# Product of the query and key weights over eight PSUM banks, its weights loaded in block pairs, and a value bias spread by a matmul

**Profile.** The page is one execution under the profiler, slowest core; times in us unless marked ns, Lnnn a source line. Parts: engine busy times, 40 slices in busy tenths (PEclk is TensorE's granted clock), DMA queues, the critical chain, the costliest instruction groups (busy, mean ns, idle before and its releaser), DMA issues.

```text
span 340.7 us, 5679 instructions; the slowest of 8 cores (336.4 to 340.7 us)
## 1 busy us (share of the span) xinstructions
PE 301.4 (88%) x2018; PEld 150.7 (44%) x2051; DVE 152.1 (45%) x351; ACT 146.2 (43%) x314; POOL 12.4 (4%) x22
## 2 busy tenths in 40 slices
PE   0748999996999999999999999999999989999920
PEld 0212444442555647445454545544454444555410
DVE  0113343523000102446657866764663676666553
ACT  2322000000232141535757577566755766666662
POOL 0009400000000000000000000000000000000000
PEclk9995999997999999999999999999999999999965
DMA  6999999999800294000000321331131131111113
GB/s 97 316 267 180 154 158 147 165 166 165 139 0 2 39 289 168 3 0 2 0 1 2 123 90 48 114 123 62 63 125 63 62 125 62 64 63 64 64 63 123
DMA packets 15900, 33.75 MB, mean 99 GB/s; under 512 B 3264, under 2 KB 6464, under 8 KB 15872
## 3 DMA queue, kind: packets, MB, share of 16 engines
q1 hardware_dynamic: 8464, 23.34, 21.3%
q0 software_dynamic: 7408, 10.04, 20.4%
HBM read 35.02 MB, written 8.39 MB: 127 GB/s over the span
## 4 chain that ended last, share of the span: by engine, by line
PE 67%; DMA 18%; DVE 4%; issue 3%; SPq 3%; POOL 2%; ACT 2%; DVEq 0%; ACTq 0%; POOLq 0%
PE ps L488 16%; PE ps L532 16%; DMA wqT_sb<-wqT 14%; PE ps L504 12%; PE ps L290 9%; DMA P_sb<-xt 4%; PE ps L329 4%; PE ps L550 2%; PE ps L560 2%; SPq L439 1%; DVE xs_sb L666 1%; PE ps L342 1%; SPq L441 1%; DVE HT_sb L694 1%; PE ps L516 1%
## 5 line engine op out<-in xcount | busy, mean ns | idle before, releaser
L227 PE MATMUL ps<-wv_sb,xT_sb 128*128 128x512 bf16 x251 | 60.0, 396 | 17.1 <-DVE xT_sb L359 16.3
L532 PE MATMUL ps<-V_sb,P_sb 128*128 128x512 bf16 x262 | 62.0, 379 | 0.9 <-issue 0.5
L488 PE MATMUL ps<-xT_sb,Kp_sb 128*128 128x512 bf16 (+3 forms) x312 | 60.6, 346 | 0.5 <-issue 0.2
L227 PEld LDWEIGHTS ps<-wv_sb,xT_sb 128*128 128x128 bf16 x256 | 25.4, 101 | 50.7 <-issue 24.4
L504 PE MATMUL ps<-xT_sb,B_sb 128*128 128x512 bf16 x188 | 43.2, 379 | 0.8 <-DVE xs_sb L666 0.5
L805 ACT ACTIVATE HT_sb<-ps,b1x_sb,w1c_sb 128x128 bf16<-128x128 f32 x80 | 29.7, 460 | 27.8 <-PE ps L544 27.8
L488 PEld LDWEIGHTS ps<-xT_sb,Kp_sb 128*128 128x128 bf16 x320 | 29.2, 98 | 27.1
L430 ACT ACTIVATE B_sb<-ps 128x1024 bf16<-128x1024 f32 x8 | 8.2, 1024 | 76.6 <-PE ps L290 76.6
L532 PEld LDWEIGHTS ps<-V_sb,P_sb 128*128 128x128 bf16 x272 | 25.6, 98 | 29.4 <-issue 0.2
L290 PE MATMUL ps<-wqT_sb,wkT_sb 128*128 128x512 bf16 x124 | 29.9, 395 | 3.6 <-DMA wqT_sb<-wqT 3.3
L364 DVE TENSOR_TENSOR V_sb<-ps,bvb_sb 128x1024 bf16<-128x1024 f32 x16 | 19.2, 1222 | 28.7 <-PE ps L227 27.5
(11 more groups left out here) (98 smaller groups left out, 219.7 us busy)
## 6 DMA issues: line engine op xcount, KB each, us to landing
xs_sb<-x SPq DMA_DIRECT2D x16, 512.0 KB, 4.9
z<-xs_sb SPq DMA_DIRECT2D x16, 512.0 KB, 2.8
Kp_sb<-wv SPq DMA_DIRECT2D x8, 512.0 KB, 10.5
P_sb<-xt SPq DMA_DIRECT2D x8, 256.0 KB, 11.1
xT_sb<-xt POOLq DMA_DIRECT2D x2, 1024.0 KB, 19.6
wkT_sb<-wkT POOLq DMA_DIRECT2D x1, 2048.0 KB, 35.3
wqT_sb<-wqT POOLq DMA_DIRECT2D x1, 2048.0 KB, 47.0
P_sb<-wvT POOLq DMA_DIRECT2D x1, 2048.0 KB, 58.0
```

The costliest lines, as they stand in the source:

```text
L227: return t.matmul(ps[:, k * 1024 + vt * 512:k * 1024 + vt * 512 + 512], xT[:, kc * T + tt * 128:kc * T + tt * 128 + 128], wv[:, kc * D + v ...
L488: ins = t.matmul(ps[:, BASE[k] + s0:BASE[k] + s0 + sw], Kp[:, kc * T + jc * 128:kc * T + jc * 128 + 128], xT[:, kc * T + i0 + s0:kc * T + ...
L532: ins = t.matmul(ps[:, k * 1024 + vt * 512:k * 1024 + vt * 512 + 512], P[:, o:o + 128], V[:, jc * VS + vt * 512:jc * VS + vt * 512 + 512], ...
```

**Starting point.**

| | us |
|---|---|
| median of 3 runs | 342.78 |
| the profiled execution, its own time | 342.3 |
| its span on the slowest core | 340.7 |
| TensorE matmuls busy (share of the span) | 301.4 (88%) |
| VectorE, ScalarE busy | 152.1, 146.2 |
| V's waits for x^T columns loaded by GpSimd's queue (two waits) | 0.9 |
| B's wait for the Wq^T load (one wait) | 4.3 |

**Computes.**

```python
queries = minibatch @ Wq + bq            # minibatch: 8 x 2048 x 1024
keys    = minibatch @ Wk + bk
values  = minibatch @ Wv + bv
logits  = einsum('bik,bjk->bij', queries, keys)
logits  = where(causal, -inf, logits)
probs   = softmax(logits, axis=1) / sqrt(1024)      # over the queries
x = layernorm(x + (x + einsum('bij,bjv->biv', probs, values)))
# per token: 1024 -> 64, relu(s*W1 + b1) . W2 with 16 inner units each, 64 -> 1024
x = layernorm(x + ffn(x))
```

**Change tried.** The bias of V is loaded as one row (1 x 1024, f32) by ScalarE's own DMA queue, cast by VectorE, multiplied by a row of ones on TensorE into PSUM pair 3 and copied to the 128-row tile by ScalarE. The 256 KB load of the spread bias leaves GpSimd's queue. The load of the network's input weights (Win) waits for the first GpSimd load of x^T, and its cast and column sums come later among the V tiles. Wk^T and Wq^T come as eight pairs of blocks. B computes four of its eight row blocks at once, contraction block by contraction block, in all eight PSUM banks, waiting for one pair of weight blocks at a time; then the other four as before. The bias products all stand behind the last four blocks. The pairs used by the first K' tiles and the bias columns are renumbered.

```diff
@@ gpsimd
-            g.dma_start(out=bvb[:, :], in_=bvb_h).then_inc(sBv, 16)
...
-            g.dma_start(out=wkT[:, :].rearrange("p (c o) -> p c o", c=NDC),
-                        in_=wkT_h.rearrange("(c p) o -> p c o", p=128)).then_inc(sWk, 16)
-            g.dma_start(out=wqT[:, :].rearrange("p (c o) -> p c o", c=NDC),
-                        in_=wqT_h.rearrange("(c p) o -> p c o", p=128)).then_inc(sWq, 16)
+            for kc in range(NDC):
+                g.dma_start(out=wkT[:, kc * D:(kc + 1) * D],
+                            in_=wkT_h[kc * 128:(kc + 1) * 128, :]).then_inc(sWk[kc], 16)
+                g.dma_start(out=wqT[:, kc * D:(kc + 1) * D],
+                            in_=wqT_h[kc * 128:(kc + 1) * 128, :]).then_inc(sWq[kc], 16)
@@ tensor
+            t.wait_ge(vSet, 2)
+            t.wait_ge(vBr, 1)
+            for vt in range(2):
+                ins = t.matmul(ps[:, 3 * 1024 + vt * 512:3 * 1024 + vt * 512 + 512],
+                               gTs[M:M + 1, 0:128], bvrh[:, vt * 512:(vt + 1) * 512],
+                               start=True, stop=True)
+            ins.then_inc(pBv, 1)
             for kc in range(6):
...
                 for tt in range(4):
+                    if kc == 0 and tt == 3:
+                        t.wait_ge(aBv, 1)
...
-                if tt == 9:
+                if tt == 13:
...
-            t.wait_ge(sWk, 16)
-            t.wait_ge(sWq, 16)
             t.wait_ge(sCst, 48)
+            def bmm(dc, h, kc):
+                o = BP[dc] * 1024 + h * 512        # BP = (3, 2, 0, 1, 2, 0, 1, 2)
+                return t.matmul(ps[:, o:o + 512],
+                                wkT[:, kc * D + dc * 128:kc * D + dc * 128 + 128],
+                                wqT[:, kc * D + h * 512:kc * D + h * 512 + 512],
+                                start=(kc == 0), stop=(kc == 7))
             t.wait_ge(vWc, 1)
-            for dc in range(NDC):
...
+            for kc in range(6):
+                t.wait_ge(sWk[kc], 16)
+                t.wait_ge(sWq[kc], 16)
+                for dc in range(4):
+                    if kc == 0 and dc >= 1:
+                        t.wait_ge(vV, 13 + dc)
+                    for h in range(2):
+                        bmm(dc, h, kc)
...
+            for dc in range(4):
+                for h in range(2):
+                    for kc in (6, 7):
+                        ins = bmm(dc, h, kc)
+                ins.then_inc(pB, 1)
+            for dc in range(4, NDC):
+                t.wait_ge(aB, (2, 3, 4, 5)[dc - 4])
                 for h in range(2):
                     for kc in range(NDC):
...
@@ vector
+            v.wait_ge(sBv, 16)
+            v.tensor_copy(bvrh, bvrf).then_inc(vBr, 1)
             for kc in range(NDC):
                 v.wait_ge(sX0[kc], 16)
...
@@ scalar
+            a.dma_start(out=bvrf, in_=bvr_h).then_inc(sBv, 16)
             for kc in range(NDC):
...
+                if kc == 0:
+                    a.wait_ge(pBv, 1)
+                    a.activation(bvb[:, :], pair(3), AF.Identity).then_inc(aBv, 1)
@@ sync
+            s.wait_ge(sX1[0], 16)
             s.dma_start(out=winf.rearrange("p (c m) -> p c m", c=NDC),
```

More of the change, by code:

```diff
@@ L77, in build_nc @@
     bv_h = din("bvT", [128, 8])
-    bvb_h = din("bvb", [128, D])
+    bvr_h = din("bvr", [1, D])
     win_h = din("win", [D, M])
@@ L157, in build_nc @@
     winf = B[:, 0:2 * NDC * M].bitcast(F32)
+    bvrf = B[M:M + 1, 2048:4096].bitcast(F32)
+    bvrh = B[M:M + 1, 4096:5120]
     sWv = [sem(f"sWv{k}") for k in range(8)]
@@ L161, in build_nc @@
     sX1 = [sem(f"sX1_{k}") for k in range(4)]
-    sX2, sX3, sWk, sWq, sBv, sWvT = sem("sX2"), sem("sX3"), sem("sWk"), sem("sWq"), sem("sBv"), sem("sWvT")
+    sX2, sX3, sBv, sWvT = sem("sX2"), sem("sX3"), sem("sBv"), sem("sWvT")
+    sWk = [sem(f"sWk{k}") for k in range(8)]
+    sWq = [sem(f"sWq{k}") for k in range(8)]
     sCst, sFfn, sFb, sWin, sZst = sem("sCst"), sem("sFfn"), sem("sFb"), sem("sWin"), sem("sZst")
@@ L181, in build_nc @@
         sem("aRs"), sem("aH"), sem("aSq2"), sem("aLn2"), sem("aRs2"))
+    vBr, pBv, aBv = sem("vBr"), sem("pBv"), sem("aBv")
     emptied = {}
@@ L190, in build_nc @@
     wp, up, qkp = BANK6 + 128, BANK6 + 136, BANK6 + 144
-    VWP = (2 * 1024, 2 * 1024 + 512, BANK6 + 256)
+    VWP = (1024, 1024 + 512, BANK6 + 256)
+    BP = (3, 2, 0, 1, 2, 0, 1, 2)
+    KP = (0, 1, 2, 0)
     VWT = ((0, 7), (7, 7), (14, 2))
@@ L275, in _ @@
                     ins.then_inc(pCs, 1)
-            t.wait_ge(sWk, 16)
-            t.wait_ge(sWq, 16)
             t.wait_ge(sCst, 48)
-            t.wait_ge(vWc, 1)
-            for dc in range(NDC):
[L282 to L286, removed]
+            def bmm(dc, h, kc):
[4 more added lines that the diff above has]
+                                start=(kc == 0), stop=(kc == 7))
@@ new lines, in _ @@
+            t.wait_ge(vWc, 1)
+            for kc in range(6):
[6 more added lines that the diff above has]
+                        bmm(dc, h, kc)
+            t.wait_ge(sWk[6], 16)
+            t.wait_ge(sWq[6], 16)
+            t.wait_ge(sWk[7], 16)
+            t.wait_ge(sWq[7], 16)
+            for dc in range(4):
[3 more added lines that the diff above has]
+                ins.then_inc(pB, 1)
@@ L294, in _ @@
-                ins.then_inc(pB, 1)
[L295 to L302, removed]
+                        ins = bmm(dc, h, kc)
@@ new lines, in _ @@
+                ins.then_inc(pB, 1)
+                for d2 in (2 * dc - 8, 2 * dc - 7):
+                    for kc in range(NDC):
+                        t.matmul(ps[:, wp + d2:wp + d2 + 1],
+                                 wqT[:, kc * D + d2 * 128:kc * D + d2 * 128 + 128],
+                                 bk[:, kc:kc + 1], start=(kc == 0), stop=(kc == 7))
+                    for kc in range(NDC):
+                        t.matmul(ps[:, up + d2:up + d2 + 1],
+                                 wkT[:, kc * D + d2 * 128:kc * D + d2 * 128 + 128],
+                                 bq[:, kc:kc + 1], start=(kc == 0), stop=(kc == 7))
@@ L320, in _ @@
             for u in range(4):
-                k = (1, 2, 0, 1)[u]
+                k = KP[u]
                 if u == 0:
@@ L346, in _ @@
                 ins.then_inc(pVw, 1)
-        emptied[0] = (aK, 6)
-        emptied[1] = (aK, 8)
-        emptied[2] = (vVw, 4)
+        emptied[0] = (aK, 8)
+        emptied[1] = (vVw, 4)
+        emptied[2] = (aK, 6)
         @block.vector
@@ L359, in _ @@
                 v.tensor_copy(xT3[:, kc, 0:512], x0f[:, kc * 512:(kc + 1) * 512]).then_inc(vX0, 1)
-            v.wait_ge(sBv, 16)
+            v.wait_ge(aBv, 1)
             def vevac(tt, k):
@@ L364, in vevac @@
                 v.tensor_tensor(V3[:, tt, 0:D], pair(k), bvb[:, :], ALU.add).then_inc(vV, 1)
[L366 to L371, removed]
+            for tt in range(8):
+                vevac(tt, tt % 4)
             for tt in range(8, 16):
                 vevac(tt, (tt - 8) % 3)
-                if tt == 10:
+                if tt == 11:
+                    v.wait_ge(sWin, 16)
+                    v.tensor_copy(winc2[:, :], winf).then_inc(vOne, 1)
+                if tt == 14:
                     v.wait_ge(pCs, 1)
@@ L427, in _ @@
                              AF.Identity).then_inc(aWv, 1)
+                if kc == 0:
+                    a.wait_ge(pBv, 1)
+                    a.activation(bvb[:, :], pair(3), AF.Identity).then_inc(aBv, 1)
             for dc in range(NDC):
                 a.wait_ge(pB, dc + 1)
-                a.activation(B[:, dc * D:(dc + 1) * D], pair((8 + dc) % 3),
+                a.activation(B[:, dc * D:(dc + 1) * D], pair(BP[dc]),
                              AF.Identity).then_inc(aB, 1)
@@ L433, in _ @@
             for u in range(4):
-                k_evac(a, u, (1, 2, 0, 1)[u])
+                k_evac(a, u, KP[u])
         @block.sync
@@ L882, in _host_layout @@
         "bvT": get("L0_attn_bv").reshape(8, 128).T,
-        "bvb": np.broadcast_to(get("L0_attn_bv")[None, :], (128, D)),
+        "bvr": get("L0_attn_bv").reshape(1, D),
         "win": get("L0_ffn_Win"),
```

**Estimate beforehand.** TensorE was taken as the chain from about 34 us to the end. Removing B's wait and slow clock (5.96 us) and 0.5 us in V gave 342.8 - 6.0 - 0.5 = 336.3 us, range 333.8 to 339.6.

**After the run.** Faster: a run takes 1.3% less time than it did.

| | before | after |
|---|---|---|
| median, us (lowest to highest) | 342.12 (340.40 to 343.17), 4 runs | 337.94 (336.94 to 339.32), 4 runs |
| ratio, 95% interval | | 0.9866 (0.9830 to 0.9903) |
| span of the profiled execution, slowest core | 340.7 | 336.8 |

The kernel became 4.2 us faster by the medians; 6.5 us had been predicted. From here on "third quarter" is columns 1024 to 1535 of x^T, which V needs at its ninth token tile, and "fourth quarter" the rest.

What follows compares the result with a forecast made beforehand.

Steps and rivals of the forecast that it cites:

- The wait ahead of B, 4.28 us, goes: Between V's end and B: TensorE's 4.28 us wait for the whole of Wq^T vanishes, B starting on the first weight pair.
- The slow first block, 1.68 us, goes with it: At B's start: the first block, 5.54 us at granted clock 0.68 against 3.86 for the next, loses its extra 1.68 us.
- V gains 0.5 us because 256 KB, the spread bias, leave the queue ahead of its columns of x^T: In V: two short waits for x^T, 0.9 us together, shrink; 0.5 us taken as gain.
- The last weight pair lands at about 80 us as before: In B: the last pair, due at about 80 us, lands within the first six contraction blocks' 48 matmuls, over 10 us.
- A late one-row bias gives the time away at the start: Counter-case at the front: slow bias load starts V some 6 us later, kernel about 342 us; held unlikely, no separate chance.

**Why the prediction was right in its main mechanism, with too large a gain.**

The main cause of the outcome is the removed wait for whole weight matrices ahead of B = Wq Wk^T. Before, TensorE stood between V and B until all of Wq^T had landed, 3.86 us on the average of eight cores. With the waits for all sixteen weight blocks put back in the changed kernel, and nothing else, it took 345.46 us, against 337.94 us with the change and 342.06 us before it; with the block pairs and the eight-bank B alone, without the rest of the change, it took 339.04 us.

**The wait ahead of B, 4.28 us, goes.** Right: after the change B's first matmul follows V's last without a gap on every core. But 4.28 us was one core's; the cores' waits lay between about 2 and 5 us, 3.86 on average.

**The slow first block, 1.68 us, goes with it.** Right: behind the wait the granted clock had been 0.68 and B's first 16 matmuls took 5.30 us instead of 3.61. Six of the eight cores had paid that before; after the change none does. The time from B's start to that of the next product, K' = B^T x^T, shrank by only 0.95 us on average, not 1.68: two cores had never paid, and the new order of B is itself a little longer, 33.5 to 33.7 us on the cores of the new kernel where those two had taken 33.1.

Both terms together were forecast at 5.96 us from the slowest core. Slowest core against slowest core they measured 6.00 us (4.44 of wait, counted up to the point at which the next product could start, and 1.56 of B), over the average of eight cores 4.81 us (3.86 + 0.95). So their size was right for the core from which it was read and too large for the average.

**V gains 0.5 us because 256 KB, the spread bias, leave the queue ahead of its columns of x^T.** This is the step that failed: V's end moved by 0.05 us on average, and on the slowest cores of the two profiles from about 76.3 to 78.7 us, that is later. The short waits for the second quarter of x^T (columns 512 to 1023) did go: all eight cores ran the first eighty matmuls behind the last input block in one piece. With Win, the network's input weights, loaded early in both kernels, the one-row bias brought V's end 1.07 us forward on average, more than the 0.5 us forecast. But the change also moved the Win load into the time in which the third and fourth quarters (columns 1024 to 2047) are loaded, and the prediction gave that no price. These two loads then landed 21.9 to 24.3 us after their issue instead of 18.3 to 20.6, and two cores waited 1.1 and 2.2 us for the third quarter, the second of them the slowest core. With the Win load put back to the start in the changed kernel, the four small loads behind it with it, no core waited there, V ended 0.94 us earlier on average and the kernel took 336.46 us, near the 336.3 predicted, though by other sizes of the terms. The prediction counted the bytes that left the queue and not the transfer that was put beside it.

**The last weight pair lands at about 80 us as before.** Wrong, without harm: with the waits for all blocks put back in the changed kernel, B started at 81.87 us on average, 2.2 us later than before. In the changed kernel itself the work block by block hid this; with the waits put back it is most of why the kernel was even slower than before the change.

**A late one-row bias gives the time away at the start.** It did not happen: the row had landed and its cast begun at 2.92 us, the copy to 128 rows ended at 8.70 us, and V's first product, which waits for other loads, began at 10.57 us. Yet the front part as a whole (one-row bias and later Win load) bought nothing that can be measured: without it, with the block pairs and the eight-bank B alone, the kernel took 339.04 us against 337.94, the intervals overlap, and K' started on average only 0.12 us later.

Of the 2.3 us between the gain forecast and the gain measured, 0.7 us are in the time before, whose median a fourth run moved from 342.78 to 342.12 us.

A second suspect is the lower clock at which four cores of the changed kernel ran the start of V after a stop of 2.4 to 2.6 us (three others kept the full clock after stops of the same length). It was not shown to be a cause of the missing time, nor ruled out: with that stop filled by eight neutral matmuls the clock stayed at full level there on all cores, but every core then waited for the third quarter, which on some came later than in the changed kernel, and the kernel took 338.89 us. With Win loaded early three cores, the slowest among them, still ran V's long stretch in 39.8 us where others at the full clock took 38.15; what that is worth in the kernel's time stays open.

**What to carry to other kernels.**

When a product waits for a whole operand, put as many output blocks in PSUM as there are banks and loop over the contraction block by block as the blocks land; in this kernel the wait, the slow clock behind it and later delays of the stream went together. Take the size of such a wait from all cores, not from the slowest one of one execution. A load moved out of the way is moved into some other load's way: look for who waits for the transfers that run at its new place.

**What the runs showed of the hardware that was not expected.**

A 256 KB load of small rows (64 f32 each) on the sync engine's queue, with four small loads of constants behind it, cost GpSimd's casting loads more than its bytes when it ran beside them. With it late, the two 1 MB loads of x^T landed 23.0 us after their issue on the average of eight cores (21.9 to 24.3), with it early and nothing else changed 18.7 us (17.5 to 20.1). Its bytes alone are worth 1.6 us at the 159 GB/s that a core moved before the change (an estimate). From 34 to 45 us a core moved 148 to 152 GB/s on average in the three kernels with the late load and 158 to 159 in the three with the early one, at a DMA share above 1 in all of them. The Trainium skill, "DMA: Bandwidth & Descriptors", section "Queues, rings and completion order", says that each DMA engine takes the queues that have work in turn, packet by packet; the trace agrees in so far as the columns of x^T landed later when the Win load ran beside them, but no view here shows the order of the packets.

VectorE's cast of a 128 x 512 f32 block took 0.43 us alone. On six of eight cores of the changed kernel it started 0.25 to 0.27 us after GpSimd had begun to issue a 1 MB load, and took 0.92 to 0.94 us; on the other two it started 0.46 and 0.63 us after and took 0.73 and 0.54 us. So on all eight it ended 1.17 to 1.20 us after that issue began, as if it had been held up rather than slowed (an inference from these times). Here are that cast and that issue on the slowest core (start us, us).

```profile
28.32 0.94 DVE L394 CAST xT_sb<-P_sb 128x512 bf16<-128x512 f32 x1 [1.41 <-DMA P_sb<-xt]
```

```profile
28.06 0.94 POOL L214 DMA_DIRECT2D xT_sb<-xt  x1
```

On the six cores it made V's last stop longer by about half a microsecond. The Trainium skill, "GPSIMD Engine Reference", section "Specifications", lists GpSimd's SBUF interfaces as shared with VectorE, with contention for VectorE instructions that run in a 2-port mode or have two SBUF inputs; whether the cast is such an instruction, and whether this is the reason here, was not tested.
